# Context products of the left/right/self layer as 64-row tiles in three rounds, evicted by ScalarE

### What is the reference?

```python
u = einsum('bid,bjd->bij', h, h) / sqrt(D)       # Gram product
a = softmax(u, axis=-1)
delta = a * adj
attn = delta / (sum(delta, -1, keepdims=True) + 1e-10)
hl, hs, hr = h @ wl.T + b_l, h @ ws.T + b_s, h @ wr.T + b_r
ctx = (attn * upper) @ hl + diag(attn)[..., None] * hs + (attn * lower) @ hr
h = relu((ctx - mean(ctx)) / sqrt(var(ctx) + 1e-12) * g + beta)
```

### What was edited?

The adjacency of the second graph of a pair is loaded with its halves of j swapped, and h has 64 more columns, a copy of part of the first graph, so that the second graph's left, right and Gram products come out in the swapped order of j. The triangles are packed so that the first of the two context blocks has all of the contraction for 64 output rows at a time, and the second only the 64x64 block that is left; the empty 64x64 blocks are not multiplied. Both graphs of a pair are done together, in the banks of both stages. ScalarE evicts four tiles of 64x384 with the scale, VectorE adds the self part. The orders of the engines are changed accordingly, and the last layer-norm step of stage B on ScalarE moves into the next cycle.

```diff
     def pe_side_contexts(...)
-    def pe_side_contexts(self, pe, k, g):
-        nc = self.nc
-        if g == 0:
-            pe.wait_ge(self.ET_ready.sem, at(self.ET_ready, k, 1))
-        for n in (2 + 3 * g, 3 + 3 * g):
-            pe.wait_ge(self.free[n % 2].sem, at(self.free[n % 2], k, n // 2 + 1))
-        pe.wait_ge(self.ctx_free.sem, at(self.ctx_free, k, g))
-        nc.tensor.matmul(self.ctx[:, 0:D], self.ET[:, g, 0, :], self.left[:, g, :], start=True, stop=False)
-        nc.tensor.matmul(self.ctx[:, 0:D], self.ET[:, g, 1, :], self.right[:, g, :], start=False, stop=True
-                         ).then_inc(self.ctx_full.sem, 1)
+    def pe_side_contexts(self, pe, k, other, other_done):
+        nc = self.nc
+        pe.wait_ge(self.ET_ready.sem, at(self.ET_ready, k, 1))
+        pe.wait_ge(self.free[0].sem, at(self.free[0], k, 4))
+        pe.wait_ge(self.free[1].sem, at(self.free[1], k, 3))
+        pe.wait_ge(self.ctx_free.sem, at(self.ctx_free, k, 0))
+        pe.wait_ge(other.ctx_free.sem, at(other.ctx_free, other_done, 0))
+        for g in range(G):
+            for half, linear in enumerate((self.left, self.right)):
+                rows = slice(half * HP, (half + 1) * HP)
+                nc.tensor.matmul(self.banks[g ^ half][rows, 0:D], self.ET[:, g, 0, rows], linear[:, g, :],
+                                 start=True, stop=False)
+        for g in range(G):
+            for half, linear in enumerate((self.right, self.left)):
+                rows = slice(half * HP, (half + 1) * HP)
+                place = slice((g ^ half) * HP, (g ^ half) * HP + HP)
+                ins = nc.tensor.matmul(self.banks[g ^ half][rows, 0:D], self.ET[place, g, 1, rows],
+                                       linear[place, g, :], start=False, stop=True)
+        ins.then_inc(self.ctx_full.sem, 1)
     def pe_gram(...)
-        self.h_copied(pe, k)
+        pe.wait_ge(self.h_ready.sem, at(self.h_ready, k, 1))
     def act_h(...)
+        if self.kind == 1:
+            nc.scalar.activation(self.hT_f[:, :, T:TW], self.hT_f[:, :, P:P + HP], ACT.Copy).then_inc(self.h_ready.sem, 1)
+            act.wait_ge(self.h_ready.sem, at(self.h_ready, k, 1))
+    def act_contexts(self, act, k):
+        nc = self.nc
+        act.wait_ge(self.ctx_full.sem, at(self.ctx_full, k, 1))
+        act.wait_ge(self.t_ready.sem, at(self.t_ready, k, 0))
+        act.wait_ge(self.r_done.sem, at(self.r_done, k, 1))
+        for g in range(G):
+            for half in range(2):
+                rows = slice(half * HP, (half + 1) * HP)
+                nc.scalar.activation(self.c[rows, g, :], self.banks[g ^ half][rows, 0:D], ACT.Copy,
+                                     scale=self.r[rows, g:g + 1]).then_inc(self.ctx_free.sem, 1)
     def dve_scale_context(...)
-            ins = nc.vector.scalar_tensor_tensor(out=self.c[:, g, :], in0=self.ctx[:, 0:D], scalar=self.r[:, g:g + 1],
-                                                 in1=self.self_[:, g, :], op0=ALU.mult, op1=ALU.add)
+            dve.wait_ge(self.ctx_free.sem, at(self.ctx_free, k, 2 * g + 2))
+            dve.wait_ge(self.self_ready.sem, at(self.self_ready, k, g + 1))
+            nc.vector.tensor_tensor(self.c[:, g, :], self.c[:, g, :], self.self_[:, g, :], ALU.add
+                                    ).then_inc(self.c_ready.sem, 1)
     TensorE, cycle_1
                 B1.pe_linears(pe, k, 0, (0,))
-                A1.pe_context(pe, k + 1, 0)
                 B1.pe_linears(pe, k, 0, (1,))
-                A1.pe_context(pe, k + 1, 1)
+                A1.pe_side_contexts(pe, k + 1, B1, k)
...
                     A1.pe_transpose_h(pe, k + 2)
-                B1.pe_context(pe, k, 0)
                 if more:
                     A1.pe_gram(pe, k + 2)
-                B1.pe_context(pe, k, 1)
+                B1.pe_side_contexts(pe, k, A1, k + 2)
     ScalarE, cycle_1
                 A1.act_exps(act, k + 1)
+                if late:
+                    B1.act_rstd(act, k - 1)
                 B1.act_h(act, k)
...
                 A1.act_self(act, k + 1, 1)
+                A1.act_contexts(act, k + 1)
...
                     A1.act_h(act, k + 2)
-                B1.act_rstd(act, k)
+                B1.act_contexts(act, k)
     VectorE, end of cycle_1
                 A1.dve_normalise(dve, k + 1)
-                B1.dve_scale_context(dve, k, 0)
                 if more:
                     A1.dve_low_h(dve, k + 2)
+                    A1.dve_row_max(dve, k + 2)
+                    A1.dve_negate(dve, k + 2)
+                B1.dve_scale_context(dve, k, 0)
                 B1.dve_stats(dve, k, 0)
                 if more:
-                    A1.dve_row_max(dve, k + 2)
+                    A1.dve_side(dve, k + 2, 0, 0)
+                B1.dve_scale_context(dve, k, 1)
+                B1.dve_stats(dve, k, 1)
                 B1.dve_aggregate(dve, k, 0)
-                B1.dve_scale_context(dve, k, 1)
-                B1.dve_stats(dve, k, 1)
-                if more:
-                    A1.dve_negate(dve, k + 2)
                 B1.dve_aggregate(dve, k, 1)
-                if more:
-                    A1.dve_side(dve, k + 2, 0, 0)
```

More of the change, by code:

```diff
@@ L30 @@
 T = G * P
+HP = P // 2
+TW = T + HP
 HEADS = 12
@@ L236, in __init__ @@
         n = len(names)
-        self.biases = [[places[:, n * j + i, :] for i in range(n)] for j in range(2)]
-        self.gamma, self.beta = places[:, 2 * n, :], places[:, 2 * n + 1, :]
+        self.gamma, self.beta = places[:, 0, :], places[:, 1, :]
+        self.biases = [[places[:, 2 + n * j + i, :] for i in range(n)] for j in range(2)]
         self.gammaT, self.betaT = columns[:, 0, :], columns[:, 1, :]
@@ L252, in __init__ @@
         dram = core.dram
-        self.bv, self.bq_raw, self.bk_raw = places[:, 0, :], places[:, 1, 0:C], places[:, 2, 0:C]
-        self.beta = places[:, 3, 0:1]
+        self.bv, self.bq_raw, self.bk_raw = places[:, 0, :], places[:, 1, 0:C], places[:, 1, C:2 * C]
+        self.beta = places[:, 1, 2 * C:2 * C + 1]
         super().__init__(core, 3, [(self.bv, dram["l3_bv"].partition_broadcast(P)), (self.bq_raw, dram["l3_bq"]),
@@ L1238, in sb @@
             return ctx.enter_context(nc.sbuf_tensor(f"{self.tag}_{name}", shape, dt))
-        self.hT_f = sb("hT", [P, C, T])
-        self.hT = Split(sb("hT_hi", [P, C, T], F32R), sb("hT_lo", [P, C, T], F32R))
+        self.hT_f = sb("hT", [P, C, TW])
+        self.hT = Split(sb("hT_hi", [P, C, TW], F32R), sb("hT_lo", [P, C, TW], F32R))
         self.adj = sb("adj", [P, 2, G, P])
@@ L1282, with __init__ @@
 class MessagePlaces:
-    def __init__(self, core, ctx, tag):
+    def __init__(self, core, ctx, tag, index):
         def sb(name, shape):
             return ctx.enter_context(core.nc.sbuf_tensor(f"{tag}_{name}", shape, F32))
+        first = 2 + index * len(GraphConstants.BIASES[1])
+        biases = core.constant_places[:, first:first + 2, :].rearrange("p b d -> p (b d)")
+        self.uw = biases[:, 0:2 * T].rearrange("p (g s i) -> p g s i", g=G, s=2)
+        self.u = biases[:, 2 * T:3 * T].rearrange("p (g i) -> p g i", g=G)
         self.adjT = sb("adjT", [P, 2, G, P])
@@ L1300, with __init__ @@
     SCORE_TILE = 32
-    def __init__(self, core, places, own, kind, weights, biases):
+    def __init__(self, core, places, own, banks, kind, weights, biases):
         index, tag = places.index, places.tag
@@ L1305, in __init__ @@
         self.weights, self.biases = weights, biases
+        self.width = TW if kind == 1 else T
         sig = lambda n, per: core.signals(f"{tag}_{n}", per)
@@ L1310, in __init__ @@
         self.r, self.q, self.e, self.E = places.r, places.q, places.e, places.E
-        self.ring, self.U, self.ctx = places.ring, places.U, places.ctx
+        self.ring, self.U, self.ctx, self.banks = places.ring, places.U, places.ctx, banks
         if kind == 1:
             self.left, self.right, self.self_, self.self_bias = own.left, own.right, own.self_, own.self_bias
-            self.ET, self.junk, self.sum_e, self.sum_d = own.ET, own.junk, own.sum_e, own.sum_d
+            self.ET, self.sum_e, self.sum_d = own.ET, own.sum_e, own.sum_d
             self.diag, self.diag_r, self.row_max, self.shift = own.diag, own.diag_r, own.row_max, own.shift
@@ L1337, in __init__ @@
             self.u_cleared = core.signals.once(f"{tag}_u_cleared", 1)
-        self.ctx_full = sig("ctx_full", G)
-        self.ctx_free = sig("ctx_free", G)
+        self.ctx_full = sig("ctx_full", 1 if kind == 1 else G)
+        self.ctx_free = sig("ctx_free", 2 * G if kind == 1 else G)
+        self.c_ready = sig("c_ready", G) if kind == 1 else self.ctx_free
+        self.h_ready = sig("h_ready", 1) if kind == 1 else None
         self.var_ready = sig("var_ready", G)
@@ L1358, in __init__, with by_i, by_j @@
             self.final_done = sig("final_done", 1)
+    def by_i(self, g):
+        return slice(g * P, (g + 1) * P)
+    def by_j(self, g):
```

(126 more changed lines are left out.)

57 lines of the change are left out of this document (24 added, 33 removed).

### What does the profiler show before the change?

How to read it: one execution, slowest core, us unless ns; L and a number is a source line. 1 busy time by engine, 2 the same in 40 slices (tenths; PEclk the granted TensorE clock), 3 DMA queues, 4 the chain that set the end, 5 groups by cost and what they waited for, 6 DMA issues and landing times. The chain is left out here.

```text
span 3145.1 us, 80999 instructions
## 1 busy us (share of the span) xinstructions
PE 3042.2 (97%) x27200; PEld 2786.6 (89%) x27200; DVE 2433.4 (77%) x5046; ACT 1643.6 (52%) x5686; POOL 1068.4 (34%) x1097
## 2 busy tenths in 40 slices
PE   7999999997999999999999999999999979999998
PEld 6999999986999999999988999999999869999997
DVE  6888888885877887788877777777777657887876
ACT  5777777773333333333333333333333338888887
POOL 2333333322344444344443222222222224444443
PEclk9999999998999999999999999999999989999999
DMA  4111111102011011111111111111111111111110
GB/s 145 43 41 46 42 40 46 42 27 93 29 38 40 31 37 38 40 35 33 39 42 63 50 50 50 50 50 50 50 50 45 41 38 54 52 48 52 52 53 32
DMA packets 145230, 149.21 MB, mean 47 GB/s; under 512 B 9744, under 2 KB 142736, under 8 KB 145168
## 3 DMA queue, kind: packets, MB, share of 16 engines
q1 hardware_dynamic: 145168, 148.42, 14.8%
HBM read 98.05 MB, written 50.33 MB: 47 GB/s over the span
## 5 line engine op out<-in xcount | busy, mean ns | idle before, releaser
L818 ACT ACTIVATE l_probs<-l_s,l_s_shift 128x128 f32<-128x128 f32 x1536 | 593.5, 397 | 4.5 <-DVE l_s_shift L970 4.4
L825 ACT ACTIVATE l_probsT<-l_back 128x512 f32<-128x512 f32 x384 | 216.6, 599 | 171.7 <-PE l_back L662 171.7
L818 ACT ACTIVATION_READ_ACCUMULATOR l_probs<-l_s,l_s_shift 128x1 f32 x1536 | 300.9, 196 | 0.0
L111 PE MATMUL second_ring<-graph_weight_hi,second_hT_hi 128*128 128x384 f32 x768 | 282.5, 368 | 0.3 <-DVE second_hT_lo L1588 0.3
L111 PE MATMUL first_ring<-graph_weight_hi,first_hT_hi 128*128 128x384 f32 x768 | 267.0, 348 | 8.5 <-DVE first_hr L1643 8.0
L961 DVE TENSOR_TENSOR l_s<-l_SO,l_bias 128x1536 f32<-128x1536 f32 x128 | 225.0, 1758 | 53.9 <-PE l_SO L653 42.0
L113 PE MATMUL second_ring<-graph_weight_hi,second_hT_lo 128*128 128x384 f32 x768 | 258.2, 336 | 0.0
L113 PE MATMUL first_ring<-graph_weight_hi,first_hT_lo 128*128 128x384 f32 x768 | 258.1, 336 | 0.0
L112 PE MATMUL second_ring<-graph_weight_lo,second_hT_hi 128*128 128x384 f32 x768 | 257.8, 336 | 0.0
L112 PE MATMUL first_ring<-graph_weight_lo,first_hT_hi 128*128 128x384 f32 x768 | 257.7, 336 | 0.0
L1785 POOL TENSOR_SCALAR second_t<-second_t 128x768 f32<-128x768 f32 x63 | 174.9, 2776 | 237.7 <-DVE second_t L1735 237.7
(11 more groups left out here) (222 smaller groups left out, 9483.0 us busy)
## 6 DMA issues: line engine op xcount, KB each, us to landing
x_mid<-x SPq DMA_DIRECT2D x96, 384.0 KB, 2.5
x<-x_mid SPq DMA_DIRECT2D x96, 384.0 KB, 3.2
x<-in_x SPq DMA_DIRECT2D x32, 384.0 KB, 3.2
out<-x SPq DMA_DIRECT2D x32, 384.0 KB, 2.5
l_adj<-in_adj SPq DMA_DIRECT2D x64, 128.0 KB, 2.8
first_adj<-in_adj SPq DMA_DIRECT2D x64, 128.0 KB, 2.3
second_adj<-in_adj SPq DMA_DIRECT2D x64, 128.0 KB, 2.1
first_adjT<-in_adjT SPq DMA_DIRECT2D x32, 128.0 KB, 2.5
```

What stands on the lines that cost most here:

```text
L111: nc.tensor.matmul(out, lh, rh, start=c == 0, stop=False)
L818: ins = nc.scalar.activation(probs[:, g, r, c, :], s[:, g, r, c, :], ACT.Exp, bias=s_shift[:, g, r, c:c + 1], accum_out=s_sum[:, g, c, r:r ...
L825: nc.scalar.activation(probsT[:, g, c].rearrange("p r k -> p (r k)"), back[slot][:, :], ACT.Copy).then_inc(back_free[slot].sem, 1)
```

### How fast was the old version?

| what | value |
|---|---|
| median of 3 runs | 3145.13 us |
| profiled execution: time, span | 3147.3 us, 3145.1 us |
| busy over the span | PE 97%, DVE 77%, ACT 52%, POOL 34% |
| window 1000 to 1600 us (inside the changed phase), busy | PE 600.0, DVE 481.3, ACT 192.9, POOL 253.3 us |
| its granted TensorE clock | 1.00 |
| one cycle there (from one Gram product of A to the next, 1300.59 to 1328.99 us) | 28.4 us |
| VectorE, 128x384: context scale and add, statistics, side with bias | 618, 557, 553 ns |

### What happened to the run time?

New time over old: 1.0334, so slower.

The changed kernel takes 3252.17 us (median of 4 runs, 3249.23 to 3252.59) against 3146.2 us of the kernel before in the same comparison: the ratio is 1.0334, 95% interval 1.0319 to 1.0348, 106 us slower. The forecast was 3177 us, with a range up to 3200 us.

A forecast was written before the change was run, and what follows sets the result against it. TensorE was taken to bound the left/right/self phase, busy in all of each 28.4 us cycle; -1.29 + 1.4 + 1.1 = +1.2 us, times 31 cycles = +37 us, a little taken off, gave 3177 us, range 3142 to 3200.

The forecast's parts named there:

- A Gram product behind its transposes waits out the h copies: First stage's Gram product, directly behind the transposes, also waits for the extra 192-column copy: 1.4 us of TensorE idle per cycle.
- The second Gram product waits behind evictions and the rstd step: Second stage: four evictions and a later rstd step delay the h copies to near 6.5 us; about 1.1 us idle.
- Three rounds instead of four save 0.645 us in each stage: Context products of both stages: if 64-row tiles run side by side, 1.29 us of TensorE work leave each cycle.
- Everything else in the cycle keeps its length: Rest of the cycle: VectorE and ScalarE keep enough slack for the ring slots; no further term in the sum.
- A little is gained at the borders of the phase: Borders of the left/right/self phase: they gain a round or two, one reason to take a little off +37 us.

### Why the kernel became slower, and where the prediction was wrong

The main cause is that TensorE, which was busy in all of each 28.4 us cycle, waits twice per cycle after the change, each time with a Gram product that needs ScalarE's copies of h; a cycle takes 31.46 us. The first wait comes from TensorE's new order, which has stage A's Gram product directly behind the transposes of h, where a context product of 1.29 us had filled the time of the copies. The second comes from ScalarE: it runs stage B's rstd step (the layer norm's reciprocal standard deviation) ahead of the h copies, as before, but since it now evicts four tiles and VectorE adds and takes its statistics only behind these, that step begins 4.53 us after the contexts instead of 1.79 us. With stage B's contexts put ahead of the first Gram product the time fell from 3252.2 to 3202.4 us; with the rstd step put behind the h copies it fell to 3216.9 us; with both it was 3170.3 us, against 3146.7 us of the kernel before. So 82 of the 106 us go with these two places in the orders.

Point by point, with the forecast of 3177 us made from +1.2 us per cycle:

- *A Gram product behind its transposes waits out the h copies, estimated 1.4 us.* Right. The trace after shows 1.36 us of idle and, start to start, 1.53 us. The same move alone in the kernel before cost 1.28 us per cycle by the trace (40 us of its 70 us; the other 30 us was a wait for the one PSUM bank). Its idle time was 1.02 us; the other 0.34 us of the changed kernel are about the new copy of 192 columns (0.36 us).
- *The second Gram product waits behind evictions and the rstd step, estimated 1.1 us.* The mechanism was right, the term too small: it starts 1.66 us later. The evictions follow one another at 0.60 us and not at 0.5 us, and VectorE's aggregates end 4.5 us after the contexts and not 4.1 us.
- *Three rounds instead of four save 0.645 us in each stage, 1.29 us per cycle.* This is the step that failed most. The tiles run side by side, but the three rounds take 2.25 us in stage B and 2.45 us in stage A (there with what the products on either side lose) where four took 2.58 us: 0.43 us saved, start to start. With four whole rounds put back into the changed kernel the time rose by 18.5 us, 0.6 us per cycle, of which about 0.38 us lie at the rounds and the products beside them. I had multiplied a whole round by the number of rounds and counted nothing for the changes between whole array, half columns and quarters. Each round is two passes of 0.32 us, start to start; the pass ahead of a change of tile shape takes 0.43 us and the pass behind one 0.37 us, so a change costs about 0.16 us, and there are three in each stage. The Trainium skill, page "TensorEngine Tiling (Array Packing)", section "Key Properties", says that a change of tiling mode drains TensorE; the trace fits this, with these 0.16 us at each change.
- *Everything else in the cycle keeps its length.* Nearly: the two Gram products take 0.28 us more. Against 1.34 us in the flow of whole-array work, one after a wait takes 1.43 us, one right behind 64x64 tiles 1.44 us, and one after a wait with 128x64 tiles behind it 1.53 us. So 0.10 us of the 0.28 us are one more piece of a change of tile shape.
- *A little is gained at the borders of the phase.* Wrong in sign: about 11 us are lost there (106 us less 31 x 3.06 us). By the two traces 3 us come in ahead of stage B's first delta transpose and 7 us behind the 31 cycles, with single waits of up to 4.0 us. Part of the latter goes with the clock: behind a wait of 3.6 us the granted clock was 0.50, the 1.2 GHz level, and a Gram product took 2.93 us instead of 1.60 us. Which wait counts how much was not tried.

The sum therefore had to read -0.43 + 1.53 + 1.66 + 0.28 = +3.0 us per cycle in place of -1.29 + 1.4 + 1.1 = +1.2 us. The side of the forecast was right and so were both waits; the size was off by a factor of three, as the saving was counted three times too high and the waits about a quarter too low. Of the missing 1.8 us per cycle the saving is 0.86 us, the waits 0.69 us and the Gram products 0.28 us. Since the terms nearly cancel in the forecast, these errors fell wholly on the result.

The 24 us that stay with both orders mended are about 12 us at the borders and 0.4 us per cycle: VectorE has its normalisation later, 1.35 us instead of 0.09 us after the second Gram product's start, and frees a ring slot (a PSUM buffer of the linear products) up to 0.6 us too late. Why VectorE is late is only argued: the path from product to statistics is longer (0.60 us evictions by ScalarE, then an addition by VectorE), and VectorE's new order has it wait for a Gram product and a left product ahead of its additions (0.36 and 0.54 us in that run). Neither was taken back alone.

### What carries over to other kernels?

When an engine is busy all the time, read what its small instructions stand between: a product of 1.29 us that fills the time of another engine's copy is free work, and moving it costs the time that it had filled (1.28 us per cycle here, when it alone was moved). Before counting a saved round of array tiles in full, look in a trace for the start-to-start distance at a change of tile shape. Where a gain and its costs are of like size, put the error of each term into the range, not that of their sum.

### What did the runs show of the hardware that was not expected?

- Three rounds in 128x64 and 64x64 tiles take 2.25 to 2.45 us, against 1.94 us for three times 0.645 us; a change of tile shape costs about 0.16 us, 0.11 us in the pass ahead of it and 0.05 us in the pass behind it.
- ScalarE's evictions of 64x384 from PSUM into SBUF start 0.60 us apart, each 0.58 us long, so they do not overlap in the records, whereas stage A's three h copies of 128x256 from PSUM, each 0.38 us long, take 0.92 us together. The runs do not show what makes the difference.
- A Gram product of six 128x128 float32 matmuls takes 1.34 us in the flow of work and 1.43 us when TensorE has waited ahead of it, at a granted clock of 1.00.
- Waits of 1.4 us twice per cycle of 31.46 us left the granted clock at 1.00 (1000 to 1600 us); behind a single wait of 3.6 us at the end of the phase it was 0.50 (1745 to 1750 us).
